# Part of the casts from f32 to bf16 moved from casting DMA to load, GpSimd copy and store

**Profiler page.** One profiled execution on the slowest core, in us unless ns is written; L12 is line 12 of the kernel. 1 busy time (PEld: TensorE's weight loads), 2 busy tenths in 40 slices (PEclk: granted clock), 3 DMA queues, 4 the chain that ended last, 5 costly groups with the idle time before them and its releaser, 6 DMA issues.

```text
span 9681.5 us, 74856 instructions; the slowest of 8 cores (9637.9 to 9681.5 us)
## 1 busy us (share of the span) xinstructions
PE 7180.7 (74%) x28800; PEld 2753.5 (28%) x28800; DVE 1898.7 (20%) x2503; ACT 1620.2 (17%) x2244; POOL 33.7 (0%) x68
## 2 busy tenths in 40 slices
PE   0000399777776679899989799777676599999898
PEld 0000144211112234343434344111112243434343
DVE  0000273133332200000000572232332201010101
ACT  0000000344442010101010001344441110101010
POOL 0000000000000000000000000000000000000000
PEclk9999999877777889999999899777777799999999
DMA  9999622100003654444444422100004744454444
GB/s 118 111 111 110 108 78 88 41 29 31 27 27 123 208 146 171 151 171 152 170 151 165 110 78 80 39 26 27 33 20 163 206 149 173 146 175 150 170 148 157
DMA packets 423211, 1098.09 MB, mean 113 GB/s; under 512 B 228433, under 2 KB 277585, under 8 KB 367825
## 3 DMA queue, kind: packets, MB, share of 16 engines
q1 hardware_dynamic: 282066, 824.83, 25.3%
q0 software_dynamic: 8704, 134.22, 11.8%
q10 hardware_dynamic: 132096, 134.25, 4.3%
HBM read 1026.07 MB, written 268.44 MB: 134 GB/s over the span
## 4 chain that ended last, share of the span: by engine, by line
PE 58%; SPq 13%; DMA 10%; DVE 8%; ACT 7%; issue 2%; another core or an unknown queue 1%; ACTq 1%; DVEq 0%; POOLq 0%
PE pb L717 17%; SPq L112 12%; PE pb L381 9%; PE pb L687 8%; PE pb L753 6%; ACT arena_b L499 6%; PE pb L430 5%; DVE linv_sb L558 4%; DMA arena_a<-w_bf 4%; PE pb L623 3%; PE pb L531 3%; DMA arena_b<-w_bf 3%; PE pb L540 3%; DMA arena_b<-wo_bf 3%; PE pb L562 3%
## 5 line engine op out<-in xcount | busy, mean ns | idle before, releaser
L381 PE MATMUL pb<-arena_a,arena_b 128*128 128x512 bf16 x4096 | 891.5, 381 | 1195.0 <-DMA arena_b<-wq_bf 1188.1
L717 PE MATMUL pb<-arena_a,arena_b 128*128 128x512 bf16 x8192 | 1770.7, 379 | 9.1 <-ACT arena_a L694 7.4
L687 PE MATMUL pb<-arena_b 128*128 128x512 bf16 x4096 | 926.8, 384 | 261.6 <-DMA arena_b<-w_bf 215.2
L717 PEld LDWEIGHTS pb<-arena_a,arena_b 128*128 128x128 bf16 x8192 | 800.1, 98 | 979.7 <-issue 18.5
L499 ACT ACTIVATE arena_b<-pb,consts 128x512 bf16<-128x512 f32 x1280 | 966.3, 776 | 438.1 <-PE pb L491 224.7
L753 PE MATMUL pb<-arena_a,arena_b 128*128 128x512 bf16 x4096 | 909.1, 380 | 40.8 <-DMA arena_a<-w_bf 32.7
L381 PEld LDWEIGHTS pb<-arena_a,arena_b 128*128 128x128 bf16 x4096 | 402.2, 98 | 1683.6 <-issue 1205.3
L766 DVE TENSOR_TENSOR farena<-pb,xc_sb 128x512 f32<-128x512 f32 x128 | 88.5, 691 | 3693.7 <-PE pb L759 3693.7
L531 PE MATMUL pb<-arena_b,ones_cb 128*1 128x512 bf16 x1280 | 571.6, 447 | 241.9 <-ACT arena_b L499 152.7
L623 PE MATMUL pb<-arena_b 128*128 128x512 bf16 x2048 | 506.4, 413 | 241.8 <-DMA arena_b<-wo_bf 212.5
L491 PE MATMUL pb<-arena_b 128*128 128x512 bf16 x1280 | 607.8, 516 | 20.0 <-DMA arena_b<-v_hbm 20.0
(11 more groups left out here) (47 smaller groups left out, 2177.6 us busy)
## 6 DMA issues: line engine op xcount, KB each, us to landing
arena_b<-w_bf SPq DMA_DIRECT2D x256, 1024.0 KB, 4.9
arena_b<-w_bf SPq DMA_DIRECT2D x256, 512.0 KB, 3.3
arena_a<-w_bf SPq DMA_DIRECT2D x32, 4096.0 KB, 14.1
arena_b<-wo_bf SPq DMA_DIRECT2D x32, 2048.0 KB, 9.2
w_bf<-w2T POOLq DMA_DIRECT2D x8, 4096.0 KB, 780.2
xc_sb<-x SPq DMA_DIRECT2D x128, 256.0 KB, 4.0
y_hbm<-farena ACTq DMA_DIRECT2D x32, 1024.0 KB, 10.3
xc_sb<-y_hbm SPq DMA_DIRECT2D x128, 256.0 KB, 4.3
```

Source lines behind the costliest of these rows:

```text
L381: tmm = C.pe(lambda e, bk=bk, off=off, dc=dc, sb=sb: e.matmul(bk.t[:, :], AB[:, off + dc * 128: off + (dc + 1) * 128], AA[:, xT_o + dc * S ...
L687: tmm = C.pe(lambda e, bk=bk, woff=woff, dc=dc: e.matmul(bk.t[:, 0:STILE], AB[:, woff + dc * 128: woff + (dc + 1) * 128], AB[:, yT_o + dc ...
L717: tmm = C.pe(lambda e, bk=bk, woff=woff, ec=ec: e.matmul(bk.t[:, 0:STILE], AB[:, woff + ec * 128: woff + (ec + 1) * 128], AA[:, h1_o + ec ...
```

**Timings so far.**

- time of the profiled execution: 9683.05 us
- its span on the slowest core: 9681.5 us
- other timed runs: 9696.59 us, 10236.6 us
- TensorE busy (matmul): 7180.7 us, 74%
- VectorE, ScalarE, GpSimd busy: 20%, 17%, 0%
- granted TensorE clock, mean, each core: 0.902 to 0.904
- mean DMA rate: 113 GB/s

**Reference program.**

```python
def attn(x, Wq, Wk, Wv, Wo):
    q, k, v = (heads(x @ W.T) for W in (Wq, Wk, Wv))      # 16 heads of 128
    q, k = rope(q), rope(k)
    scores = where(causal, q @ k.T / sqrt(128), -inf)
    return merge(softmax(scores) @ v) @ Wo.T

def ffn(x):                                               # 2048 -> 4096 -> 4096 -> 2048
    x = relu(x @ W1 + b1)
    x = relu(x @ W2 + b2)
    return x @ W3.T + b3

x = layernorm(x + attn(x))
x = layernorm(x + ffn(x))
```

**Change tried.** The casts of x (both sequences), Wq, Wk and Wv no longer go over GpSimd's casting DMA. They are cut into chunks of 128 x 1024: SyncE loads a chunk in f32 to SBUF, GpSimd copies it to bf16, ScalarE's queue stores it to HBM. Two chunk buffers alternate. Wo, W1, W2 and W3 stay with the casting DMA and are now issued first. The chunks of sequence 1 are issued after sequence 0's Q, K and V stage. The semaphores of the chunks (`cfl`, `cbs`, `pool`) are among those that a barrier waits for. The causal mask table shrinks from 2048 columns to 896, of which each mask is a window.

```diff
+        CW = 1024
+        FST_O = 4096
+        chain_state = [{"cons": None} for _ in range(2)]
+        chain_idx = [0]
+
+        def cast_chunks(chunks):
+            for dst, srcap, w in chunks:
+                c = chain_idx[0] % 2
+                chain_idx[0] += 1
+                stc = chain_state[c]
+                fst = FA[:, FST_O + c * CW: FST_O + c * CW + w]
+                bst = cstb[:, c * CW: c * CW + w]
+                C.ld(m_cfl[c], fst, srcap, waits=[stc["cons"]])
+                tok_cp = C.emit("gp",
+                                lambda e, bst=bst, fst=fst: e.tensor_copy(bst, fst),
+                                waits=[(m_cfl[c], m_cfl[c].n),
+                                       (m_cbs[c], m_cbs[c].n)], inc=s_pl)
+                stc["cons"] = (s_pl, tok_cp)
+                C.stq(m_cbs[c], dst, bst, waits=[(s_pl, tok_cp)])
+            return [(m, m.n) for m in m_cbs]
...
-        tk_xcast = [None] * B
-        tk_xcast[0] = cast_x(0)
-        tk_wq = cast_dram(m_cw["wq"], wq_bf, wqT_t, H * 128, 1024)
-        tk_wk = cast_dram(m_cw["wk"], wk_bf, wkT_t, H * 128, 1024)
-        tk_wv = cast_dram(m_cw["wv"], wv_bf, wvT_t, NEB * 128, 256)
-        if B > 1:
-            tk_xcast[1] = cast_x(1)
         tk_wo = cast_dram(m_cw["wo"], wo_bf, woT_t, NEB * 128, 256)
         tk_w1 = cast_dram(m_cw["w1"], w1_bf, w1T_t, NE1 * 128, 1024)
         tk_w2 = cast_dram(m_cw["w2"], w2_bf, w2T_t, NE2 * 128, 512)
         tk_w3 = cast_dram(m_cw["w3"], w3_bf, w3T_t, NEB * 128, 128)
...
+        tk_xcast[0] = cast_chunks(xchunks(0))
+        tk_wq = cast_chunks(chunks_rows(wq_bf, wqT_t, H, ND * 128))
+        tk_wk = cast_chunks(chunks_rows(wk_bf, wkT_t, H, ND * 128))
+        tk_wv = cast_chunks(chunks_rows(wv_bf, wvT_t, NEB, ND * 512))
...
             C.barrier()
+            if b == 0 and B > 1:
+                tk_xcast[1] = cast_chunks(xchunks(1))
...
-                                masks[:, j * 512:(j + 1) * 512]),
+                                masks[:, 384 - 128 * j: 896 - 128 * j]),
```

More of the change, by code:

```diff
@@ L158, in build_program @@
     sin_t = nc.dram_tensor("sin_t", [128, S], F32, kind="ExternalInput")
-    mask_t = nc.dram_tensor("masks", [128, 2048], BF16, kind="ExternalInput")
+    mask_t = nc.dram_tensor("masks", [128, 896], BF16, kind="ExternalInput")
     out_t = nc.dram_tensor("out", [B, S, D], F32, kind="ExternalOutput")
@@ L210, in build_program @@
         m_gy = [C.new_sem(f"gy{i}") for i in range(4)]
+        s_pl = C.new_sem("pool")
+        m_cfl = [C.new_sem("cfl0"), C.new_sem("cfl1")]
+        m_cbs = [C.new_sem("cbs0"), C.new_sem("cbs1")]
         m_dbg = C.new_sem("dbg", no_barrier=True)
@@ L218, in build_program @@
                  ND * STILE + 2 * ND * 128 + 2 * NE1 * 128 + (NE2 - NCH1) * 512)
-        WF = max(2 * S + 4 * 512, 5 * D)
+        WF = max(2 * S + 4 * 512, 5 * D, 8192)
         AA = nc.alloc_sbuf_tensor("arena_a", [128, WA], BF16)
@@ L222, in build_program @@
         FA = nc.alloc_sbuf_tensor("farena", [128, WF], F32)
-        masks = nc.alloc_sbuf_tensor("masks_sb", [128, 2048], BF16)
+        masks = nc.alloc_sbuf_tensor("masks_sb", [128, 896], BF16)
         stats = nc.alloc_sbuf_tensor("stats", [128, 8], F32)
@@ L240, in build_program @@
         xc_sb = nc.alloc_sbuf_tensor("xc_sb", [128, 2 * 512], F32)
+        cstb = nc.alloc_sbuf_tensor("cstb", [128, 2 * 1024], BF16)
         banks = [Bank(st.enter_context(nc.psum_tensor(f"pb{i}", [128, 512], F32)))
@@ L270, in cast_dram, with chunks_rows @@
             return tok
[L272 to L276, removed]
-        tk_xcast = [None] * B
-        tk_xcast[0] = cast_x(0)
-        tk_wq = cast_dram(m_cw["wq"], wq_bf, wqT_t, H * 128, 1024)
-        tk_wk = cast_dram(m_cw["wk"], wk_bf, wkT_t, H * 128, 1024)
-        tk_wv = cast_dram(m_cw["wv"], wv_bf, wvT_t, NEB * 128, 256)
-        if B > 1:
-            tk_xcast[1] = cast_x(1)
+        CW = 1024
[17 more added lines that the diff above has]
+            return [(m, m.n) for m in m_cbs]
+        def chunks_rows(dst_t, src_t, nrow128, width):
+            out = []
+            for i in range(nrow128):
+                for c0 in range(0, width, CW):
+                    w = min(CW, width - c0)
+                    out.append((dst_t.ap()[i * 128:(i + 1) * 128, c0:c0 + w],
+                                src_t.ap()[i * 128:(i + 1) * 128, c0:c0 + w], w))
+            return out
         tk_wo = cast_dram(m_cw["wo"], wo_bf, woT_t, NEB * 128, 256)
@@ L288, in build_program @@
         tk_w3 = cast_dram(m_cw["w3"], w3_bf, w3T_t, NEB * 128, 128)
+        tk_xcast = [None] * B
+        xchunks = lambda b: [(xb_hbm.ap()[b, r:r + 128, c0:c0 + min(CW, D - c0)],
+                              xap[b, r:r + 128, c0:c0 + min(CW, D - c0)],
+                              min(CW, D - c0))
+                             for r in range(0, S, 128) for c0 in range(0, D, CW)]
+        tk_xcast[0] = cast_chunks(xchunks(0))
+        tk_wq = cast_chunks(chunks_rows(wq_bf, wqT_t, H, ND * 128))
+        tk_wk = cast_chunks(chunks_rows(wk_bf, wkT_t, H, ND * 128))
+        tk_wv = cast_chunks(chunks_rows(wv_bf, wvT_t, NEB, ND * 512))
         xT_o = 0
@@ L356, in build_program @@
                              xb_hbm.ap()[b, :, dc * 128:(dc + 1) * 128],
-                             waits=[tk_xcast[b], (s_pe, prev_f_last)], transpose=True)
+                             waits=list(tk_xcast[b]) + [(s_pe, prev_f_last)],
+                             transpose=True)
             if b == 0:
@@ L373, in build_program @@
                         wsrc.ap()[h * 128:(h + 1) * 128, :],
-                        waits=[wtok, pan_freed[bi], (s_pe, prev_f_last)])
+                        waits=list(wtok) + [pan_freed[bi], (s_pe, prev_f_last)])
                     for sb in range(NSB):
@@ L422, in build_program @@
                     wv_bf.ap()[eb * 128:(eb + 1) * 128, :],
-                    waits=[tk_wv, vp_freed[bi], (s_pe, prev_f_last)])
+                    waits=list(tk_wv) + [vp_freed[bi], (s_pe, prev_f_last)])
                 for sc in range(NS):
@@ L814, in make_consts @@
     sin_tab = np.concatenate([-sinf, sinf], axis=0)
-    m = np.zeros((128, 2048), dtype=np.float32)
     r = np.arange(128)[:, None]
[L817 to L820, removed]
+    u = np.arange(896)[None, :]
+    masks = ((u - 384) >= r).astype(np.float32).astype(ml_dtypes.bfloat16)
     return cos_tab, sin_tab, masks
```

**After the run.** Run time went up by 1.4%.

The changed kernel takes 1.0135 times the time of the kernel before, 95% interval 1.0112 to 1.0158: on the 9683.05 us of before that is 131 us more, 9814 us. The profiled execution took 9827.93 us, 144.9 more. Both kernels also have executions in which one die or both show a lower clock; the ratio and what follows leave them out, and the medians of all executions (10367.29 us of 27, against 9894.09 us of 26) mix the two kinds.

A forecast was written before the change was run, and what follows sets the result against it. Where the change acts, the kernel was taken to wait for DMA, TensorE idle until 1124 us behind the casting queue. The sum was 9683 - 15 (earlier start) + 96 (batch 1's chunks) = 9764; predicted 9765 us, range 9660 to 9950.

The forecast's parts named there:

- The large term: Before attention: batch 1's 32 chunks, queued ahead of the first head's loads, leave TensorE idle for 32 x 3 = 96 us.
- the sum for the start: Before TensorE's first product: 20 chunks by about 740 us, 108 more in 324 us, transposing loads 45; start near 1109, 15 earlier.
- the price of a chunk: Chunks after the software queue empties: load 4.2 us and copy 1.4 make 5.6 per pair, 3 us per chunk with waits.
- The frame: At the start: 75.5 MB left on the casting queue take 680 us at 111 GB/s, put off to about 740 us.
- The way to the other side: Chunk loads share fully from the start, TensorE starts by about 1070 us, batch 1's chunks take 50: 9680 us, no slower.

**Why the prediction had the right direction and too small a sum.**

The forecast was 82 us slower, 9765 us: 96 lost in front of attention, 15 gained at the start. The measured ratio of 1.0135 makes it 131 us, 9814, which lies in the range of 9660 to 9950. The large term was right; the step that failed is the sum for the start, above all the price of a chunk, and the start lost 34 us instead of gaining 15. That the direction was right all the same is due to the other term, which outweighs it.

**The main cause: sequence 1's cast now stands in TensorE's way.** The prediction put 96 us on it, 32 chunks of 3 us in the queues ahead of attention's first loads. It cost 103: from the first product of Q to the first of attention the median core took 682 us before and 785 after. With these 32 chunks spread over the heads of the Q and K products, and nothing else altered, it took 682 again, and the median span fell from 9806 to 9725 us. The same copies and bytes cost nothing there, beside products during which the DMA engines were busy for 0.25 without them and 0.41 with them.

**The start: the sign was wrong.** The prediction had TensorE start 15 us earlier, and it started 34 later. The frame was right: the casting queue was expected to be empty near 740 us, and the crawl ended at 741. Three terms came out too short.

- Beside the casting DMA the hardware loads were priced at 17.6 GB/s, from the tables at the very start. (The 2.5 MB in 143.01 us that were given for it make 17.5; the DMA view counts 2.66 MB there, 18.6.) A chunk of 512 KB came every 38.4 us (14 chunks from 177 to 714 us), 13.7 GB/s, so 16 chunks were loaded by 741 us and not 20.
- A chunk behind it was priced at 3 us, half of a load of 4.2, a copy of 1.4 and some waiting. Measured is 3.21: the 112 chunks that were left took 360 us. This is where most of the start's sum failed: it took a load and a copy as the length of a pair's cycle and left the store out. But a copy waits for two transfers that run side by side, the load into its buffer and the store of the chunk two before it; they land after 4.5 to 5.4 us and 4.7 to 5.6 (medians by tensor), and with 1.04 us for the copy and the issue they make 6.4. The store ended the wait of 110 of these 112 copies, though the load of the same copy had landed only 0.2 us before it. That the load takes longer than the 4.2 us it was given because the store shares the engines with it is likely, but no run leaves the store out. The copy, 1.04 us, was priced too high, which by luck hid a third of a microsecond of this.
- From the last copy to TensorE's start it took 57 us, not 45. The 16 transposing loads themselves took 46, as priced; the landing of the last one (5.3 us) and the first weight panel (3.3) had no term.

The three account for the difference: 16 chunks instead of 20 are 4 x 3 = 12 us, 112 x 0.21 are 24, and 12 for the last; 48 us, against 1158 - 1109 = 49.

**What the new route of the start costs by itself.** With only sequence 1's cast as chunks, and the rest on the casting DMA as before, Q started at 1060 us (median of the cores), against 1125 before and 1155 in the changed kernel. So the casting DMA's shorter list gained 66 us, near the 75 worked out from 8.4 MB at 111 GB/s, and carrying x, Wq, Wk and Wv over GpSimd instead lost 96. That kernel took 1.0018 times the time of before (0.9995 to 1.0041): 66 us gained and 104 lost in front of attention leave 38, which is near the upper end of this interval.

**Two reasons for the 96 us, each shown.** The first is the casting DMA that runs at the same time. With it held back until attention, the 128 chunks took 415 us from the start of the program, 3.24 us each, and TensorE began at 486 us. The changed kernel got 16 chunks done in its first 741 us. The waits turned up elsewhere: attention then took 1586 us instead of 1218, a 512 KB load in it landing after 46.6 us. The kernel still gained 280 us on the changed one, and was 135 below the kernel before in its one execution. The second is the depth of the chain. With four chunk buffers the chunks behind the casting DMA took 296 us instead of 362, the DMA engines went from 0.79 to 0.96 busy, and Q started 62 us earlier; beside the casting DMA four buffers changed nothing.

How a hardware load fares beside the casting DMA can be read from the DMA view of the changed kernel, 250 to 700 us (packets, MB, share; casting queue, loads, stores):

```profile
q0 software_dynamic: 1587, 46.24, 90.8%
q1 hardware_dynamic: 1587, 5.77, 6.9%
q10 hardware_dynamic: 1576, 2.87, 1.7%
```

The three queues pass packet for packet, but a packet of the casting queue carries 29 KB on the average, and one of the loads 3.6: so the casting queue held the engines for 0.908 of the time. Its 1587 packets over 16 engines are one every 4.5 us, and a chunk is 128 rows of 4 KB, 8 for each engine: by estimate one row in a turn, which gives 36 us for the rows of a chunk, near the 38.4 measured. The Trainium skill, in "DMA: Bandwidth & Descriptors", section "Queues, rings and completion order", says that a DMA engine goes round the queues that have work and drains a whole packet of one before it turns to the next; the equal counts, and the 38.4 us a chunk beside the casting DMA and 3.24 without it, agree with such turns.

**Points that held.** Nothing behind the start of attention was expected to change: attention took 1216.3 us before and 1220.1 after on the slowest core, the rest 6658.6 and 6662.4. Over the eight cores the rest has a median of 6634 before and 6654 after. The profiled execution of before was 24 to 51 us quicker than five others (median core 9660 against 9684 to 9712), so these 20 us are not shown to belong to the change. The masked product kept its 425 ns with the smaller mask table. The way to the other side, chunk loads that share fully with the casting DMA, did not come about.

**What to carry to other kernels.**

Before work moves from one queue to another, ask what stands behind it in the new queue: 32 chunks that no one needed before sequence 1 began held attention's first loads for 103 us, and cost nothing when spread over a stage with idle DMA engines. A transfer in small rows beside a casting DMA with large packets crawls (38 us a chunk instead of 3.2), so what is needed first should run before the bulk is issued, not beside it; here that gained 280 us, although attention then paid 368 for the bulk. Price a chain of buffers by its whole cycle, with load and store as long as they take side by side, and look at the DMA share: at 0.79 busy, four buffers instead of two brought 296 us instead of 362, and at 0.96 little is left (more than four were not run).

**What the runs showed of the hardware that was not expected.**

- Beside a DMA that casts, a load got one small packet through for each large one of the cast: 1587 against 1587 in 450 us.
- A DMA that casts f32 to bf16 from HBM to HBM moved 111 GB/s of output with all 16 engines busy. The same work as load, GpSimd copy and store, with no casting DMA beside it, moved a chunk (512 KB in, 256 KB out) in 3.24 us: 262,144 bytes of output in that time are 81 GB/s with two buffers, and 99 GB/s at the 2.64 us that four buffers gave (296 us for 112 chunks). So the copy route came close to the casting DMA without passing it.
- A pause of 115 us in TensorE, with the granted clock at 0.52 in it (near the lower of its two levels, 1.2 GHz of 2.4), left no trace in attention behind it, which took 1218 us (median) with and without the pause.
